# Four layers on eight cores: states of the LSTM kept in f32, head values mixed in four column groups, other loads and orders

### What is the reference?

```python
x = _layernorm(x + _L0_gnn_ref(...))   # scores, mask, softmax, mix
x = _layernorm(x + _L1_gnn_ref(...))   # e = where(e >= 0, e, 0.2 * e); softmax; mix
# layer 2, LSTM over the windows of p = 1..4 tokens
g = x_t @ Wih.T + h @ Whh.T + bias
i, f, gg, o = jnp.split(g, 4, axis=-1)
c = jax.nn.sigmoid(f) * c + jax.nn.sigmoid(i) * jnp.tanh(gg)
h = jax.nn.sigmoid(o) * jnp.tanh(c)
# layer 3
eig = jnp.linalg.eigvalsh(L)
lam_max = eig[-1] + 1e-08
L_norm = 2.0 * L / lam_max - jnp.eye(N, dtype=L.dtype)
...
x1 = h + x
q = (x1 @ Wq).reshape(B, N, H, hd).transpose(0, 2, 1, 3)   # H = 4, hd = 32; k and v likewise
attn = jax.nn.softmax(scores, axis=-1)
o = jnp.einsum('bhnm,bhmd->bhnd', attn, v)
o = o.transpose(0, 2, 1, 3).reshape(B, N, D)
o = o @ Wo + bo
x2 = _layernorm(x1 + o, g2, be2)
m = jax.nn.gelu(x2 @ W1 + b1, approximate=False) @ W2 + b2
return _layernorm(x2 + m, g3, be3)
```

### Which lines change?

- State products: one f32 matmul per gate with the loaded f32 weights, in place of three fp32r ones. VectorE writes the state once and no longer makes two parts of it; the split of those weights (three steps on ScalarE, three on VectorE) is gone.
- In cells with a kept part, the product of input gate and candidate is made by GpSimd, no longer by VectorE.
- The slope of the graph attention is one Prelu on ScalarE; before, ScalarE made a scaled copy and VectorE the maximum.
- The power is scaled after every third squaring.
- The fused weights are loaded in two halves, and some loads start only once earlier ones have landed.
- Transformer: the values of one head (32 columns) are the weights and the turned probabilities the moving data, so a head's result lands turned in its own 32 partitions. The inverse totals are spread by GpSimd to 128x512, turned by TensorE and copied by ScalarE; VectorE multiplies the two. The turned result needs no further turn or copy.
- The orders of the steps on all engines are written anew to match.

The diff, cut to its core (the orders, semaphores and names of buffers are left out):

```diff
-    sync.dma_start(t["Wfuse"][:, :, :], a["fuse"]).then_inc(s["fuse_loaded"], 16)
-    load_xT(0)
-    load_xT(1)
+    for j in range(2):
+        sync.dma_start(t["Wfuse"][:, 2 * j:2 * j + 2, :], a["fuse"][:, 2 * j:2 * j + 2, :]).then_inc(s["fuse_loaded"][j], 16)
+        load_xT(j)
+    sync.wait_ge(s["fuse_loaded"][0], 16)
     load_x(0)
     load_xT(2)
+    sync.wait_ge(s["xT_loaded"][0], 16)
     load_x(1)
     load_xT(3)
+    sync.dma_start(t["Wgat"][:, :, :], a["gat"]).then_inc(s["gat_loaded"], 16)
...
+STRETCH = 3
+
+
 def normalised(k):
 
-    return k % 2 == 1
+    return k % STRETCH == STRETCH - 1
...
-    def small_slopes(a):
+    def slopes(a):
+
         act.wait_ge(s["scores_done"], a + 1)
         after(act, s["probs_ready"], a - 1)
-        nc.scalar.activation(t["score"][:, a % 2], b_score[a % 2][:, :, :], ACT.Copy, scale=ALPHA).then_inc(s["small_slope"], 1)
+        nc.scalar.activation(t["score"][:, a % 2], b_score[a % 2][:, :, :], ACT.Prelu, alpha=ALPHA).then_inc(s["scores_ready"], 1)
...
-    def leaky(a):
-
-        dve.wait_ge(s["small_slope"], a - NG + 1)
-        nc.vector.tensor_tensor(t["score"][:, a % 2], b_score[a % 2][:, :, :], t["score"][:, a % 2], ALU.max) \
...
+    def fresh_part(c):
+
+        k, b = cell(c)
+        gate = [view(x, k, b) for x in L["gate"]]
+        pool.wait_ge(s["gate_ready"][b], gates_before(k) + 2)
+        nc.gpsimd.tensor_tensor(gate[G], gate[I], gate[G], ALU.mult).then_inc(s["fresh"][b], 1)
+    return dict(split_high=split_high, fresh_kept=fresh_part)
...
-            products(k, b, g, 1, L["state_high"], L["state_low"], False, True).then_inc(s["gate_done"][b], 1)
+            nc.tensor.matmul(bank(t, k, b, g), t["raw"][:, 1, q * GATES + g, :], view(L["state"], k, b), start=False, stop=True) \
+                .then_inc(s["gate_done"][b], 1)
...
-        vec.tensor_tensor(gate[F], gate[F], state, ALU.mult).then_inc(s["parts"][b], 1)
-        dve.wait_ge(s["parts"][b], 2 * kept_before(k + 1))
+        vec.tensor_tensor(gate[F], gate[F], state, ALU.mult).then_inc(s["kept"][b], 1)
+        dve.wait_ge(s["kept"][b], kept_before(k + 1))
+        dve.wait_ge(s["fresh"][b], kept_before(k + 1))
         vec.tensor_tensor(state, gate[F], gate[G], ALU.add).then_inc(s["cell"][b], 1)
...
-        if i == p - 1:
-            vec.tensor_tensor(tokens(t, k, b), out, tanh_c, ALU.mult).then_inc(s["hidden"][b], 1)
-            return
-        vec.tensor_tensor(view(L["state_high"], k, b), out, tanh_c, ALU.mult)
-        vec.tensor_tensor(state, out, tanh_c, ALU.mult).then_inc(s["state"][b], 1)
-        dve.wait_ge(s["state"][b], carried_before(k + 1))
-        vec.tensor_tensor(view(L["state_low"], k, b), state, view(L["state_high"], k, b), ALU.subtract) \
-            .then_inc(s["hidden"][b], 1)
+        made = tokens(t, k, b) if i == p - 1 else view(L["state"], k, b)
+        vec.tensor_tensor(made, out, tanh_c, ALU.mult).then_inc(s["hidden"][b], 1)
...
-                first = k * P + h * HD
-                cols = slice(first, min(first + P, GROUP * P))
-                x = nc.tensor.matmul(flat(b_mix)[:, cols], T["probT"][:, h, k, :], flat(T["val"][:, g % 2])[:, cols],
-                                     start=True, stop=True)
+                rows = slice(h * HD, (h + 1) * HD)
+                x = nc.tensor.matmul(b_mix[rows, k, :], T["val"][:, g % 2, k, rows], T["probT"][:, h, k, :], start=True, stop=True)
         x.then_inc(s["mix_done"], 1)
 
-    def turn_mixed(g):
+    def turn_inverse(g):
+        pe.wait_ge(s["inv_spread"], g + 1)
+        pe.wait_ge(s["pT_copied"], g * HEADS + 3)
+        for k in range(GROUP):
+            x = nc.tensor.transpose(b_invT[:, k, :], T["inv_wide"][:, k, :], t["ident"][:, :])
+        x.then_inc(s["inv_turned"], 1)
...
+    def project_out(g):
         pe.wait_ge(s["mix_ready"], g + 1)
-        for k in range(GROUP):
-            x = nc.tensor.transpose(b_mixT[:, k, :], T["mixed"][:, k, :], t["ident"][:, :])
-        x.then_inc(s["mix_turned"], 1)
-
-    def project_out(g):
-        pe.wait_ge(s["mixT_copied"], g + 1)
         bias_rows(b_o, 1)
...
-    def copy_mixT(g):
-        after(act, s["o_done"], g)
-        copy(B_MIXT, T["mixedT"][:, :, :], s["mix_turned"], g + 1, s["mixT_copied"])
+    def copy_inverse(g):
+        after(act, s["mix_ready"], g)
+        copy(B_INVT, T["invT"][:, :, :], s["inv_turned"], g + 1, s["invT_copied"])
...
     def weigh_mixed(g):
-        dve.wait_ge(s["inv_ready"], g + 1)
+        dve.wait_ge(s["invT_copied"], g + 1)
         dve.wait_ge(s["mix_done"], g + 1)
-        after(dve, s["mix_turned"], g)
-        vec.tensor_tensor(T["mixed"][:, :, :].rearrange("p k (h d) -> p k h d", h=HEADS),
-                          t["psum"][B_TMIX][:, :, :].rearrange("p k (h d) -> p k h d", h=HEADS),
-                          T["inv"][:, :, :].rearrange("p h k -> p k h").unsqueeze(3).broadcast_to([P, GROUP, HEADS, HD]),
-                          ALU.mult).then_inc(s["mix_ready"], 1)
+        after(dve, s["o_done"], g)
+        vec.tensor_tensor(T["mixedT"][:, :, :], t["psum"][B_TMIX][:, :, :], T["invT"][:, :, :], ALU.mult).then_inc(s["mix_ready"], 1)
...
+    def spread_inverse(g):
+
+        pool.wait_ge(s["inv_ready"], g + 1)
+        after(pool, s["inv_turned"], g)
+        nc.gpsimd.tensor_copy(T["inv_wide"][:, :, :].rearrange("p k (h d) -> p k h d", h=HEADS),
+                              T["inv"][:, :, :].rearrange("p h k -> p k h").unsqueeze(3).broadcast_to([P, GROUP, HEADS, HD])) \
+            .then_inc(s["inv_spread"], 1)
```

More of the change, by code:

```diff
@@ L74 @@
 TENSOR = """
[L75 to L84, removed]
@@ L85 @@
-    sum_diagonal:23 project_2:3 squaring:23 state_products:6 token_products:1 squaring:24 token_products:3
-    sum_diagonal:25 squaring:25 token_products:8 rayleigh_product:0 token_products:10 rayleigh_sums:0
+    sum_squares:0 fuse:0 keys:0 fuse:1 squaring:0 values:0 squaring:1 scores:0 keys:1 sum_diagonal:2 values:1
+    scores:1 squaring:2 fuse_layer_1:0 keys:2 squaring:3 turn_probs:0 squaring:4 scores:2 mix:0 keys:3 turn_probs:1
+    sum_diagonal:5 values:2 squaring:5 mix:1 scores:3 squaring:6 turn_probs:2 values:3 squaring:7 turn_x:4 mix:2
@@ new lines @@
+    scores:4 sum_diagonal:8 turn_probs:3 values:4 squaring:8 turn_x:5 mix:3 squaring:9 scores:5 squaring:10
+    turn_probs:4 values:5 turn_x:6 mix:4 sum_diagonal:11 scores:6 turn_probs:5 values:6 turn_x:7 squaring:11 mix:5
+    scores:7 turn_probs:6 spread_1:0 squaring:12 mix:6 squaring:13 project_1:0 sum_diagonal:14 turn_probs:7 values:7
+    squaring:14 spread_1:1 spread_2:0 squaring:15 project_1:1 squaring:16 project_2:0 spread_2:1 mix:7 project_2:1
+    sum_diagonal:17 token_products:0 squaring:17 spread_1:2 squaring:18 squaring:19 token_products:2 sum_diagonal:20
@@ L107 @@
[L107 to L116, removed]
@@ new lines @@
+    slopes:7 copy_probT:6 copy_m1:0 exps:7 normalise_a:5 copy_probT:7 copy_values:7 copy_m1:1 normalise_a:6 relu_2:0
+    relu_2:1 gates:0 copy_m1:2 tanh_cell:0 normalise_a:7 gates:2 tanh_cell:2 copy_m1:3 high_W:3 gates:4 tanh_cell:4
+    relu_2:2 relu_2:3 gates:6 gates:1 tanh_cell:1 tanh_cell:6 gates:3 gates:8 tanh_cell:8 tanh_cell:3 gates:10
+    gates:5 tanh_cell:10 gates:12 tanh_cell:5 tanh_cell:12 gates:7 tanh_cell:7 gates:14 tanh_cell:14 gates:9
+    tanh_cell:9 gates:16 tanh_cell:16 gates:11 gates:18 tanh_cell:11 tanh_cell:18 gates:13 tanh_cell:13 gates:20
@@ new lines @@
+    tanh_cell:20 gates:15 tanh_cell:15 gates:17 tanh_cell:17 t_copy_m1:0 gates:19 tanh_cell:19 gates:21 tanh_cell:21
+    t_copy_x1T:0 t_copy_q:0 t_copy_m1:1 t_copy_k:0 t_copy_v:0 t_exps:0 t_copy_m1:2 t_copy_x1T:1 t_exps:1 t_copy_q:1
+    t_exps:2 t_exps:3 t_copy_k:1 t_copy_v:1 t_copy_pT:0 t_copy_pT:1 t_copy_pT:2 t_copy_pT:3 t_copy_inv:0
+    t_copy_x1T:2 t_exps:4 t_exps:5 t_exps:6 t_copy_k:2 t_copy_q:2 t_copy_m1:3 t_exps:7 t_copy_v:2 t_copy_pT:4
+    t_copy_pT:5 t_copy_pT:6 t_copy_pT:7 t_copy_inv:1 t_exps:8 t_copy_x1T:3 t_exps:9 t_exps:10 t_exps:11 t_copy_k:3
@@ new lines @@
+    t_copy_v:3 t_copy_q:3 t_copy_pT:8 t_copy_pT:9 m_copy:0 t_copy_pT:10 t_copy_pT:11 t_copy_inv:2 t_exps:12
+    t_exps:13 t_exps:14 t_exps:15 t_copy_pT:12 t_copy_pT:13 t_copy_pT:14 m_copy:1 t_copy_pT:15 t_copy_inv:3 m_gelu:0
+    m_gelu:1 m_gelu:2 m_gelu:3 m_copy:2 m_copy:3 m_gelu:4 m_gelu:5 m_gelu:6 m_copy:4 m_gelu:7 m_copy:5 m_gelu:8
+    m_gelu:9 m_gelu:10 m_gelu:11 m_norm1a:0 m_copy:6 m_copy:7 m_gelu:12 m_gelu:13 m_gelu:14 m_gelu:15 m_norm1a:1
+    m_norm1a:2 m_norm1a:3 m_norm1a:4 m_norm1a:5 m_norm1a:6 m_norm1a:7
@@ new lines @@
+    add_diagonal:2 biased:0 row_max:0 invert_trace:2 keep_square:2 biased:1 copy_fused_1:0 keep_square:3 invert:0
+    row_max:1 keep_square:4 add_diagonal:5 biased:2 row_max:2 residual:0 invert_trace:5 stats:0 invert:1 moments:0
+    keep_square:5 residual:1 keep_square:6 normalise_v:0 stats:1 biased:3 row_max:3 moments:1 keep_square:7
+    add_diagonal:8 invert:2 residual:2 invert_trace:8 normalise_v:1 stats:2 invert:3 moments:2 keep_square:8
```

(114 more changed lines are left out.)

160 lines of the change are left out of this document (60 added, 100 removed).

### What did one profiled run look like?

One profiled execution on the slowest core, in us unless ns is written; L12 is line 12 of the kernel. 1 busy time (PEld: TensorE's weight loads), 2 busy tenths in 40 slices (PEclk: granted clock), 3 DMA queues, 4 the chain that ended last, 5 costly groups with the idle time before them and its releaser, 6 DMA issues.

```text
span 258.7 us, 4944 instructions; the slowest of 8 cores (255.7 to 258.7 us)
## 1 busy us (share of the span) xinstructions
PE 213.1 (82%) x1500; PEld 182.5 (71%) x1500; DVE 203.8 (79%) x691; ACT 154.2 (60%) x427; POOL 74.3 (29%) x144
## 2 busy tenths in 40 slices
PE   2599899999999889949978778679999999897400
PEld 2379779997887778849978665447878787876300
DVE  1169998888988999988987898866659774599972
ACT  1058878883952966665572354738767979355211
POOL 3007442233300021022104331301104012078884
PEclk9999999999999999998997999979999999999955
DMA  5996000000000000000000000000000000000022
GB/s 105 285 337 182 2 1 3 3 3 0 0 3 0 3 3 0 0 0 3 0 1 0 3 0 0 3 1 1 3 0 3 0 4 0 4 0 1 20 58 85
DMA packets 6715, 7.22 MB, mean 28 GB/s; under 512 B 1185, under 2 KB 5537, under 8 KB 6434
## 3 DMA queue, kind: packets, MB, share of 16 engines
q1 hardware_dynamic: 6256, 6.63, 9.3%
q10 hardware_dynamic: 434, 0.28, 0.4%
HBM read 5.85 MB, written 1.05 MB: 27 GB/s over the span
## 4 chain that ended last, share of the span: by engine, by line
PE 45%; DVE 27%; issue 9%; POOL 9%; ACT 5%; DMA 3%; POOLq 0%; DVEq 0%; SPq 0%; ACTq 0%
PE bank L971 4%; PE bank L973 4%; PE bank L972 4%; DMA x<-in_xT_dram 3%; POOL mlp_rstd L1567 3%; PE bank L634 3%; PE bank L1200 2%; PE bank L509 2%; POOL tr_rstd L1396 2%; DVE tr_top L1323 2%; PE bank L1190 2%; PE bank L626 2%; PE bank L670 2%; DVE gate L1051 2%; ACT raw L1237 2%
## 5 line engine op out<-in xcount | busy, mean ns | idle before, releaser
L1019 ACT ACTIVATE gate<-bank,cols 128x512 f32<-128x512 f32 (+2 forms) x78 | 39.3, 564 | 17.5 <-PE bank L973 16.9
L971 PE MATMUL bank<-token_high,W_high 128*128 128x512 f32 (+2 forms) x78 | 28.1, 361 | 5.7 <-DVE token_high L1076 3.4
L960 POOL CAST token_high<-H 128x256 fp32r<-128x256 f32 (+2 forms) x12 | 9.4, 791 | 65.2 <-DVE token_low L1081 60.7
L973 PE MATMUL bank<-token_low,W_high 128*128 128x512 f32 (+2 forms) x78 | 26.8, 343 | 0.0
L972 PE MATMUL bank<-token_high,W_low 128*128 128x512 f32 (+2 forms) x78 | 26.7, 342 | 0.0
L1237 ACT ACTIVATE raw<-bank,tr_top 128x128 f32<-128x128 f32 x64 | 22.8, 398 | 5.0 <-DVE tr_top L1323 4.0
L971 PEld LDWEIGHTS bank<-token_high,W_high 128*128 128x128 f32 x78 | 15.7, 201 | 8.2 <-issue 3.6
L1025 ACT ACTIVATE gate<-cell 128x512 f32<-128x512 f32 (+2 forms) x22 | 11.1, 513 | 16.5 <-DVE cell L1053 13.1
L1394 POOL TENSOR_SCALAR tr_var<-tr_mv 128x4 f32<-128x4 f32 x12 | 3.2, 269 | 56.7 <-DVE tr_mv L295 56.6
L972 PEld LDWEIGHTS bank<-token_high,W_low 128*128 128x128 f32 x78 | 15.8, 203 | 1.1 <-issue 0.2
L973 PEld LDWEIGHTS bank<-token_low,W_high 128*128 128x128 f32 x78 | 15.8, 202 | 1.2
(11 more groups left out here) (217 smaller groups left out, 633.0 us busy)
## 6 DMA issues: line engine op xcount, KB each, us to landing
raw<-in_lstm_dram SPq DMA_DIRECT2D x2, 1024.0 KB, 9.8
x<-in_xT_dram SPq DMA_DIRECT2D x4, 256.0 KB, 8.2
X<-in_x_dram SPq DMA_DIRECT2D x4, 256.0 KB, 7.8
out_dram<-x SPq DMA_DIRECT2D x8, 128.0 KB, 1.9
Wlate<-in_late_dram SPq DMA_DIRECT2D x1, 704.0 KB, 11.7
rep<-in_affine_dram SPq DMA_DIRECT2D x1, 384.0 KB, 12.5
Wfuse<-in_fuse_dram SPq DMA_DIRECT2D x1, 256.0 KB, 3.6
bg<-bpart SPq DMA_DIRECT2D x9, 0.5 KB, 1.7
```

Of the source, the lines that this page charges most:

```text
L960: nc.gpsimd.tensor_copy(view(t["lstm"]["token_high"][k % 2], k, b), tokens(t, k, b)).then_inc(s["token_high"][b], 1)
L971: nc.tensor.matmul(bank(t, k, b, g), W[0], view(high, k, b), start=start, stop=False)
L973: return nc.tensor.matmul(bank(t, k, b, g), W[0], view(low, k, b), start=False, stop=stop)
L1019: nc.scalar.activation(view(L["gate"][g], k, b), bank(t, k, b, g), ACT.Tanh if g == G else ACT.Sigmoid, bias=t["cols"][:, q * GATES + g:q ...
```

### How long did it take before?

| | us |
|---|---|
| median of 3 runs | 260.64 (260.57 to 261.0) |
| the profiled execution | 260.46 |
| its span, slowest core | 258.7 (cores 255.7 to 258.7) |
| PE busy | 213.1 (82%) |
| DVE busy | 203.8 (79%) |
| ACT busy | 154.2 (60%) |
| POOL busy | 74.3 (29%) |

### What did the forecast say?

TensorE was taken to bound the transformer, and VectorE to be fullest in the LSTM with TensorE bounding afterwards. Gains of 8 us (transformer), 3 (LSTM) and 1 (attention) sum to 12 us: predicted 248.5 us, range 243 to 254.

### What happened to the run time?

Faster: a run takes 2.3% less time than it did.

The kernel after takes 254.6 us (median; 254.5 to 255.2) where the kernel before takes 260.6 us: ratio 0.9774, 95% interval 0.975 to 0.980. It is faster by 6.0 us; 12 us and a range of 243 to 254 us were forecast. The profiled execution took 254.58 us, with a span of 252.4 us on its slowest core.

The account below looks back on a forecast made before the run.

Parts of the forecast that it names:

- the transformer's mix: Transformer, TensorE: column groups overlap, so a group's mix falls from 3.76 to about 1.1 us; 10.4 us off over four.
- The transformer's share: Transformer: 10.4 us off TensorE, counted as 8 us because ScalarE has only 2.1 us of slack in 20.
- The step that failed: LSTM: about 15 us off VectorE outweighs about 5 us added on TensorE, which then bounds; 3 us gained.
- the ways to a loss that the forecast named: Serial column groups, 5 us of f32 on TensorE, inverse's path ending after the mix: 262 us; slower had chance 0.04.
- the added f32 work landing on TensorE: LSTM, part of the way to a loss: the added 5 us of f32 land on TensorE; slower had 0.04.
- column groups that run one after another: Transformer mix, part of the way to a loss: column groups do not overlap; slower had 0.04.
- The fresh product: LSTM: VectorE loses this product in 12 cells, 0.42 us and up each, within its relief of about 15 us.
- Start and attention: Before the LSTM: attention with its loads, slope and rarer scaling gives 1 us.
- The last part: End of the kernel, after the transformer: claimed unchanged, no gain or loss.

### Why the prediction missed

**The direction and the main cause were right.** The gain was expected mostly from the transformer's mix, because 32-column weights for four heads can run side by side on TensorE. The mix fell from 3.76 to 1.08 us a group (1.1 was expected), and the transformer from 65.9 to 60.1 us. With the same kernel but full-width mix matmuls, the transformer took 66.0 us and the kernel 260.4 us instead of 254.6. So the overlap of the four column groups is the main cause of the measured gain: it is worth 5.8 us of the 6.0, and the other parts together cancel.

**The transformer's share was put at 8 us; it is 5.8 us.** The forecast took 10.4 us off TensorE and allowed for ScalarE, which had 2.1 us of slack in 20. The mixes did lose 10.7 us. But TensorE's idle time in the stage grew from 6.2 to 8.6 us. What grew was its wait for VectorE's normalised x at the start of the stage, from 2.0 to 4.3 us on the slowest core; the forecast has no term for it. The granted clock was lower too, 0.94 or 0.97 against 0.95 to 1.00 before; on cores with 0.97 in both kernels the stage gave 6.9 us. ScalarE is a limit as well, as the forecast had it: with the 64 row sums taken off it, 5.3 us of its work, the stage became shorter by a further 1.6 us (60.1 to 58.5). In the new order two more steps stand ahead of the first scores, which come 5.9 us after the last LSTM output instead of 4.3; whether this costs anything was not tried.

**The step that failed is the LSTM: 3 us gained was forecast, 2.7 us lost was measured.** Both loads had been sized well: about 5 us more on TensorE, an estimate from the steps over 48 gates (0.86 against 0.70 us a gate of 512 columns), and 15 us less on VectorE (67.42 to 52.53 us between 75 and 150). The error was in weighing them. VectorE was the fuller engine, 22.96 of 25 us, and TensorE's 3.5 us of idle time in 25 were taken for room for its added work. But 3.4 of these 3.5 us are one wait at a hand-over, for VectorE's split of the next tokens, and TensorE stands in it before the change and after, so it had next to nothing to spare. The kernel before with only the f32 states shows it: 13 us came off VectorE, and the LSTM took 75.5 us instead of 73.3 (the kernel 1.005 of before, 1.001 to 1.008). Relief of the fullest engine bought nothing here. Of the ways to a loss that the forecast named, this one, the added f32 work landing on TensorE, came true; column groups that run one after another did not.

**The fresh product (input gate times candidate) on GpSimd was counted as relief of VectorE and cost time in the LSTM.** Put back on VectorE, it made the LSTM 1.0 us shorter in the medians (75.0 against 76.0 us), and 1.3 to 2.5 us shorter on cores of equal granted clock. At 512 columns GpSimd takes 1.27 us for it, VectorE 0.69, and VectorE's own kept product beside it is slowed from 0.69 to 1.01 us. For the whole kernel, 253.8 against 254.6 us, the intervals overlap, so a gain there is not shown. How the 2.7 us divide between the f32 states and this product stays open: 2.2 us and 1.0 to 2.5 us add up to more than the whole, and what the new order of steps does in the LSTM was not tried by itself.

**Start and attention were put at 1 us and gave 4.3 us.** 2.0 us of it is an earlier first matmul in the two profiles compared; over all profiles that first matmul lies at 7.1 to 8.3 us with the old loads and 6.1 to 7.3 us with the new, so nearer 1 us belongs to the loads. From there to the last ReLU it is 74.3 to 74.7 us in the three kernels with the old attention and 71.5 to 72.2 us in all five with the new. Which of the single Prelu, the rarer scaling and the new order gives this was not tried.

**The last part** was called unchanged; it took 0.8 us more, or 2.3 us if it is counted from the output projection of the last group. The reason stays open.

**Left open.** The pieces do not add up one by one. With the fp32r states put back in the kernel after, the time rose to 260.3 us and the LSTM to 81.9 us, 8.6 us longer than in the kernel before with the same states; there TensorE waits 5.4 us for the low part of the state. The new order of steps and the product on GpSimd are written for states that need one pass. The order of the LSTM alone was not tried. Likewise the mix alone, put into the old orders, took 266.6 and 268.2 us, slower than the kernel before by 6 to 8 us: TensorE waited 4.1 us for the spread inverse totals, and on the slowest core its granted clock fell to 0.76 from 200 to 220 us. In these orders the overlap did not pay; in the orders written for it, it did.

### What carries over to other kernels?

Where two engines are both near full and hand work to each other, moving work from the fuller to the other pays only as far as the other has idle time that is not a hand-over. Before idle time is counted as room, look at what it waits for: here one wait made up 3.4 of 3.5 us. Take the relief as worth the waits that end on the relieved engine, and no more. Small matmuls whose outputs lie in separate groups of 32 partitions are worth a changed layout, if what prepares them is ready before TensorE comes to it. Undoing a part in an order written for it can overstate that part's value (5.7 us for the f32 states, which alone cost about 1 us): try it alone in the old order too. A group's mean can hide a contention that single records show.

### What did the runs show of the hardware?

- Four f32 matmuls of 128x32 weights and 128 columns, each into its own 32 partitions, take as long as one of full width: 0.11 us from one set of four to the next, as from one full-width matmul to the next; 1.08 us for 32 records against 3.74 us, close to the 1.17 us of the scores in row groups.
- VectorE's product of two tensors of 512 columns took 1.01 us beside GpSimd's product of two tensors, and 0.69 us without it; at 336 columns 0.74 to 0.89 against 0.50 us, at 256 columns 0.62 to 0.90 against 0.40 to 0.42. The Trainium skill, "GPSIMD Engine Reference", section "1. Specifications", says that GpSimd's SBUF interfaces are shared with VectorE and that VectorE instructions with two SBUF inputs contend for them. The trace agrees at all three widths.
- TensorE's granted clock has two levels here, 1.2 and 2.4 GHz, and a stretch's figure is the mean as a share of 2.4. In the kernel before, every core waits once 1.9 us and once 1.8 to 2.0 us between 160 and 180 us; four cores had 1.00 in that stretch, three 0.91, one 0.83. In the kernel after, every core waits 3.5 us at once there, and none had 1.00: three had 0.91, five 0.83. With further waits of 2.3 and 1.9 us later in the stage, the slowest core of the kernel with the mix alone had 0.90 from 180 to 200 us and 0.76 from 200 to 220; the kernel after had 1.00 in both.
